# Start-up loads of a two-layer transformer kernel: tables packed, first loads redistributed over two queues, two scalings moved, ten unread products added

## The chip, the cores and the metric

The kernel runs on one NeuronCore of a Trainium2 chip as one launch. The metric is the device time of that launch in microseconds (us). Within the core, TensorE (PE) multiplies matrices, VectorE (DVE), ScalarE (ACT) and GpSimd (POOL) work on vectors, and SyncE (SP) only issues transfers. SP and ACT each have a hardware queue for transfers; what both issue is carried out by the same 16 DMA engines of the core.

## What is computed

Eight sequences of 256 tokens with 256 features pass through two layers. Only the beginning of the first layer matters here: gated linear attention, a cross attention with 77 context rows, and a mixture of eight experts.

```python
q = heads(x @ Wq, DK) * scale
k = heads(x @ Wk, DK)
v = heads(x @ Wv, DV)
gk = heads(jax.nn.log_sigmoid(x @ gk_w1 @ gk_w2 + gk_b2) / GATE_NORM, DK)
o = _gla_scan(q, k, v, gk)
g = (x @ Wg).reshape(B, L, N_HEADS, DV)
rms = o * jax.lax.rsqrt(jnp.mean(o * o, axis=-1, keepdims=True) + EPS)
o = rms * g_norm_w * (g * jax.nn.sigmoid(g))
x = _layernorm(x + o.reshape(B, L, VALUE_DIM) @ Wo)
...
x = _layernorm(x + cross_attention(x, ctx_768, Wq, bq, Wkv, bkv, Wo, bo))
x = _layernorm(x + experts(x))
```

## The kernel before

The eight sequences are worked on as four pairs. The two sequences of a pair, p = 0 and p = 1, have buffers of their own and their stages are interleaved on every engine by a hand-written table of turns, so that one sequence's products cover the other's vector work. The order of the first stages on PE is: `gla_keys` of both sequences (L1736, the low-rank gate product, 4 matmuls, and through `feat`, L1548, the query and key products, 16 matmuls each), then `gla_decay` (L1748, the second gate product, which reads `g1`, the gate product as ACT copied it out in `lowrank`, L685), then `tokens` (L1755, values and gates).

The stages behind them that matter: `zbias` on DVE (L952) adds the gate bias `a_b2`; ACT takes its log-sigmoid (L692 to L696); `sums` on DVE (L958 and on) makes the running sums. POOL's first instruction of the layer multiplies by `a_gn` (L1474).

The loads at the start are issued by `load_weight` (L444; L442 for weights of 96 rows), by `loads` for each sequence's input (L519 transposed input `xT`, L520 input `xtok`, L522 context in two parts), each raising a semaphore by 16. SP issues `a_w1`, `a_wq`, `a_wk`, the inputs of both sequences, `a_wv`, `a_wg`. ACT issues four small weights, then 23 constant tables one by one, then `a_wo` and the weights of the cross attention `x0`, all before its first arithmetic. `xT` lies in two rows of 1 KB for each partition, `a_wq` and `a_wk` in one of 2 KB, `a_wv`, `a_wg` and `a_wo` in one of 4 KB. `a_gn`, `x0_bv` and `x0_bo` are one row in memory that is read again for each of the 128 partitions.

Who waits for what: PE waits for `a_first` (seven loads, `a_w1`, `a_wq`, `a_wk`, `a_w2`, `a_b2`, `a_gn`, `x0_bq`) and, in `gla_keys`, for all four loads of its sequence (`a_in0`, `a_in1`). DVE waits for `a_first`, scales `x0_bq` (L837), waits for `a_weights` (26 loads), scales `a_gn` (L843), and only then begins the layer. ACT waits for `a_weights` behind its last issue, loads a function table (L637) and waits for the first scaling. POOL waits for everything. The semaphore `memsets` counts four constant fills on DVE (L821 to L824: `onemat`, `neghalf`, `ones`, `zeros`).

Of the kernel before, what the change touches and what calls it, by code (L numbers as in the profile page):

```python
# [15 lines left out]
P = 128  # L16
# [19 lines left out]
QR = 2  # L36
# [21 lines left out]
HIDDEN = 3  # L58
IDLE, IDLE_SPLIT, IDLE_CLIP = 96, 4, (4, 6)
# [5 lines left out]
BIG = 1e30  # L65

# [175 lines left out]
def build_program(nc, dram, out, early0, sent0, sent1, outs0, outs1):  # L242
    with ExitStack() as ctx:
# [5 lines left out]
        def S(name):  # L249
            if name not in sems:  # L250
# [4 lines left out]
        ident = sb("ident", [P, P])  # L255
        causal = sb("causal", [P, 3, P])
        headmask = sb("headmask", [P, 2])
        headrow = sb("headrow", [P, G, P], BF16)
        identb = sb("identb", [P, P], BF16)
        winmask = sb("winmask", [P, 2, P], BF16)  # L260
        tiebreak = sb("tiebreak", [P, TILES, E])
# [4 lines left out]
        r0, r1 = sb("r0", [P, KC, E]), sb("r1", [P, KC, E])  # L266
        reset_early = sb("reset_early", [P, E * EARLY])
        reset_late = sb("reset_late", [P, E * (TILES - EARLY)])
        tile_start = sb("tile_start", [P, TILES])
        tile_no = sb("tile_no", [P, QUANTA])  # L270
        base = sb("base", [P, 2, E])
        limit = sb("limit", [P, E])
        stride = sb("stride", [P, E])
        count_up = sb("count_up", [P, 2, P], BF16)
        row_no = sb("row_no", [P, 1])
        half_no = sb("half_no", [P, QR])
        row_up = sb("row_up", [P, 1])
        expert_no = sb("expert_no", [P, E])
        blocks = sb("blocks", [P, E])
        nobody = sb("nobody", [P, TILES0])  # L280
        zeros = sb("zeros", [P, D])
        always = {"ident": ident, "causal": causal, "headmask": headmask, "headrow": headrow, "identb": identb,
                  "winmask": winmask, "tiebreak": tiebreak, "r0": r0, "r1": r1, "reset_early": reset_early, "reset_late": reset_late, "tile_start": tile_start,
                  "tile_no": tile_no, "base": base, "limit": limit, "stride": stride, "count_up": count_up, "row_no": row_no, "half_no": half_no, "row_up": row_up, "nobody": nobody, "expert_no": expert_no, "blocks": blocks}
        always = {n: t[:] for n, t in always.items()}
# [149 lines left out]
        def load_weight(eng, n, signal):  # L435
            src = dram[n]
            dst = W.get(n, always.get(n))
# [16 lines left out]
        order1 = second_layer()  # L454

# [170 lines left out]
        def _(act):  # L626
            for n in ("a_w2", "a_b2", "a_gn", "x0_bq"):
                load_weight(act, n, "a_first")
            for n in always:
                load_weight(act, n, "a_weights")  # L630
            load_weight(act, "a_wo", "a_weights")
            for n in x0_names:
                if n != "x0_bq":
                    load_weight(act, n, "x0_weights")
            act.wait_ge(S("a_weights"), a_loads)
# [7 lines left out]
            def queries(p, n, c):  # L643
                act.wait_ge(S(f"h_q{p}"), c.at(n) + 1)
# [1505 lines left out]
```

## Time and profile before

| what | value |
|---|---|
| time, median of 3 runs | 1107.37 us (1106.27 to 1112.55) |
| the profiled execution | 1115.43 us, its span 1113.7 us |
| PE busy | 984.6 us, 88% of the span |
| DVE busy | 627.5 us, 56% |
| ACT busy | 430.7 us, 39% |
| first matmul | 10.72 us into the span |
| mean granted TensorE clock | 0.976 |

The span runs from the first to the last instruction of the program; 1.7 us of the profiled execution lie around it. The profiled execution is 8.1 us longer than the median of the plain runs. PE is the busiest engine, but its share is an average: the change touches the first 27 us alone.

### The profile page before, as it was taken

The numbers are of one execution on the slowest core, as the hardware profiler recorded it, in microseconds if no ns is written. First come the engines' busy times: TensorE is split into PE (matmuls) and PEld (weight loads), VectorE is DVE, ScalarE is ACT, GpSimd is POOL, SyncE is SP. The second block draws the span as 40 slices with busy tenths as digits, with TensorE's granted clock in tenths as the row PEclk, the third lists the DMA queues.
The fourth block names the chain that finished last, engine by engine and source line by source line (L and its number), as shares of the span: only waits on it lengthen the run. The fifth ranks groups of instructions, "written<-read, shape, count | busy, mean of one in ns | idle before, by whom it ended". The sixth has DMA issues, their size and how long they took to land.

```text
span 1113.7 us, 19839 instructions
## 1 busy us (share of the span) xinstructions
PE 984.6 (88%) x8068; PEld 700.8 (63%) x8068; DVE 627.5 (56%) x1470; ACT 430.7 (39%) x605; POOL 256.2 (23%) x282
## 2 busy tenths in 40 slices
PE   6889989988987899999998798979888997987897
PEld 3566666665575799997445465756465665644566
DVE  1753752663677564333434847685675759867343
ACT  1533523524534355655451164243416241641112
POOL 0310210130130233333332031212013110301662
PEclk9999999999998899999999999999999999998999
DMA  7013412310500791111113000200020010004437
GB/s 191 1 43 121 144 43 90 110 43 28 171 1 1 270 376 49 44 52 45 49 39 105 1 2 5 87 1 5 2 77 1 5 39 1 2 1 140 134 130 239
DMA packets 64234, 80.45 MB, mean 72 GB/s; under 512 B 12736, under 2 KB 57680, under 8 KB 63120
## 3 DMA queue, kind: packets, MB, share of 16 engines
q1 hardware_dynamic: 53392, 61.15, 16.5%
q0 software_dynamic: 5664, 15.47, 4.3%
q10 hardware_dynamic: 5088, 2.56, 1.0%
q8 instruction: 64, 1.05, 0.4%
q14 instruction: 26, 0.21, 0.1%
HBM read 46.13 MB, written 33.03 MB: 71 GB/s over the span
## 4 chain that ended last, share of the span: by engine, by line
PE 44%; issue 22%; DVE 18%; ACT 10%; POOL 2%; DMA 2%; SPq 1%; another core or an unknown queue 1%; ACTq 0%; POOLq 0%; DVEq 0%
PE ps L1548 8%; DVE sb_arena L895 6%; ACT sb_arena L662 6%; PE ps L1684 5%; PE ps L1755 3%; PE ps L1810 3%; DVE sb_arena L899 3%; PE ps L1704 2%; PE ps L1655 2%; DVE ps L916 2%; PE ps L2020 1%; PE ps L1884 1%; PE ps L1726 1%; PE ps L2038 1%; PE ps L1580 1%
## 5 line engine op out<-in xcount | busy, mean ns | idle before, releaser
L662 ACT ACTIVATE sb_arena<-ps 77x2048 f32<-77x2048 f32 (+1 forms) x64 | 116.5, 1878 | 28.1 <-PE ps L1637 26.8
L1548 PE MATMUL ps<-sb_arena,sb_wreg 128*128 128x256 f32 (+1 forms) x512 | 110.0, 363 | 7.7 <-issue 3.8
L1416 POOL TENSOR_TENSOR sb_arena<-sb_arena,sb_neghalf 128x2 f32<-128x2 f32 x40 | 28.4, 712 | 377.7 <-DVE sb_arena L861 377.7
L1548 PEld LDWEIGHTS ps<-sb_arena,sb_wreg 128*128 128x128 f32 (+1 forms) x512 | 87.7, 193 | 25.0 <-issue 8.7
L1884 PE MATMUL ps<-sb_arena 128*128 128x128 f32 x800 | 99.6, 279 | 3.7 <-issue 1.6
L1655 PE MATMUL ps<-sb_arena 32*77 32x256 f32 (+1 forms) x1024 | 77.5, 420 | 25.6 <-ACT sb_arena L662 14.6
L1884 PEld LDWEIGHTS ps<-sb_arena 128*128 128x128 f32 x800 | 96.3, 195 | 5.9 <-issue 3.3
L775 ACT ACTIVATE sb_arena<-sb_arena 128x1024 f32 x72 | 76.0, 1056 | 16.6 <-issue 13.7
L895 DVE TENSOR_REDUCE sb_arena<-ps 128x8 f32<-128x2048 f32 x32 | 71.0, 2283 | 3.6 <-PE ps L1613 3.6
L1655 PEld LDWEIGHTS ps<-sb_arena 32*77 32x77 f32 (+1 forms) x1024 | 44.8, 177 | 44.8 <-ACT sb_arena L662 24.8
L1493 POOL DMA_INDIRECT outs<-sb_arena,sb_idx x36 | 35.6, 988 | 136.0 <-ACT sb_arena L761 136.0
L922 DVE RECIPROCAL sb_arena<-ps 128x16 f32<-128x16 f32 x48 | 12.1, 251 | 95.4 <-PE ps L1692 95.3
L1591 PE MATMUL ps<-sb_headrow,sb_identb 128*32 128x512 bf16 (+1 forms) x234 | 60.7, 399 | 3.5 <-DVE sb_arena L899 3.5
L1684 PE MATMUL ps<-sb_arena,sb_va 77*32 77x256 f32 (+1 forms) x1024 | 59.6, 381 | 2.8 <-ACT sb_arena L662 2.1
L652 ACT ACTIVATE sb_nmTb<-ps 128x256 bf16<-128x256 f32 x24 | 9.2, 383 | 134.1 <-PE ps L1629 134.1
L1755 PE MATMUL ps<-sb_wreg,sb_arena 128*128 128x512 f32 x128 | 59.3, 624 | 0.2 <-DVE sb_arena L952 0.2
L1437 POOL TENSOR_SCALAR_AFFINE_SELECT sb_arena<-sb_arena 128x512 f32<-128x512 f32 x48 | 30.3, 660 | 125.5 <-ACT sb_arena L662 125.5
L899 DVE TENSOR_REDUCE sb_arena<-ps 128x16 f32<-128x1232 f32 x32 | 45.3, 1437 | 18.1 <-PE ps L1618 18.0
L867 DVE TENSOR_SCALAR sb_arena<-sb_arena 128x256 f32<-128x256 f32 x80 | 39.4, 534 | 22.6 <-POOL sb_arena L1416 22.3
L1684 PEld LDWEIGHTS ps<-sb_arena,sb_va 77*32 77x32 f32 (+1 forms) x1024 | 30.7, 110 | 28.2 <-ACT sb_arena L662 10.0
L1610 PE MATMUL ps<-sb_arena 32*128 32x256 f32 x512 | 36.7, 400 | 13.2 <-DVE sb_arena L895 13.2
L1895 PE MATMUL ps<-sb_arena 128*128 128x256 f32 x200 | 47.4, 380 | 0.0
(286 smaller groups left out, 1879.3 us busy)
## 6 DMA issues: line engine op xcount, KB each, us to landing
sb_arena<-in_m_w SPq DMA_DIRECT2D x8, 1536.0 KB, 9.1
sent<-sb_xres SPq DMA_DIRECT2D x32, 256.0 KB
sb_arena<-outs SPq DMA_DIRECT2D x16, 512.0 KB, 5.3
outs<-sb_zeros SPq DMA_DIRECT2D x4, 1664.0 KB, 9.5
sent<-sb_zeros SPq DMA_DIRECT2D x2, 2560.0 KB, 14.0
sb_arena<-in_m_w SPq DMA_DIRECT2D x16, 256.0 KB
early<-sb_xres SPq DMA_DIRECT2D x12, 256.0 KB, 2.9
sb_arena<-in_xT SPq DMA_DIRECT2D x8, 256.0 KB, 3.3
```

The lines of the kernel that those rows point to most:

```text
L662: nc.scalar.activation(dst, src, ACT.Exp).then_inc(S(f"h_PT{p}"), 1)
L775: nc.scalar.activation(arena[:, to:to + 1024], arena[:, bass.ds(blk * WORDS + 1024 * part, 1024)], ACT.Copy).then_inc(S(signal), 1)
L867: ins = v.tensor_scalar(dst[:, t, :], src[:, t, :], b.mv[:, t, 0:1], b.rstd[:, t:t + 1], ALU.subtract, ALU.mult)
L895: v.tensor_reduce(b.nm[:, :, u].rearrange("p (t r) -> p r t", t=NT), bank(p, 0, RT).rearrange("p r (t k) -> p r t k", t=NT), axis=AX.X, op ...
L899: v.tensor_reduce(b.nm[:, u * RT:(u + 1) * RT, :], bank(p, 0, RT)[:, :, 0:G * M].rearrange("p r (g k) -> p r g k", g=G), axis=AX.X, op=ALU ...
L1548: ins = mm(dst[:, m * cols:(m + 1) * cols], wt[0:rows, k, m * P:(m + 1) * P], src[0:rows, k, 0:cols], start=(k == 0), stop=(k == KC - 1))
L1591: ins = mm(bank(p, n)[low:P, first:], identb[:, low:P], headrow[:, :, :].rearrange("p g k -> p (g k)")[:, first:], start=True, stop=True, ...
L1655: ins = mm(bank(p, r)[0:c.keys, a * L:(a + 1) * L], key, b.q[rows_of(r), u // 2 if c.selfattn else u, :], start=(a == 0), stop=False, skip ...
L1684: ins = mm(bank(p, 2 + i)[rows_of(r), (g % 2) * L:(g % 2 + 1) * L], b.va[0:c.keys, kt, g * RT + r, :], b.PT[0:c.keys, g, first:first + L], ...
L1755: ins = mm(bank(p, 2 + t), b.xT[:, k, t * P:(t + 1) * P], W[wt][:, k, :], start=(k == 0), stop=(k == KC - 1))
L1884: ins = mm(to[:, m * P:(m + 1) * P], w[:, k, m * P:(m + 1) * P], slots0[j % 2].xT[:, k, :], start=(k == 0), stop=(k == KC - 1))
L1895: ins = mm(bank(1, 3)[:, 0:D], slots0[p].hT[:, m, :], work["w3"][:, m, :], start=(m == 0), stop=(m == MC - 1))
```

## The change

1. The 23 constant tables become two arrays, `tables_f` (19 of type f32, 928 columns) and `tables_b` (four of type bf16, 1152 columns), packed on the host. Each is one load; the kernel works on views of them.
2. Six loads come first and PE waits for them alone: `a_w1` and `xT` of both sequences on SP, `a_wq`, `a_wk` and `a_w2` on ACT. That is 528 KB on each queue. `gla_keys` of the first pair no longer waits for `xtok` and the context.
3. Behind them SP issues `a_wg`, the other inputs and the `x0` weights; ACT issues `a_wv`, `a_b2`, `tables_f`, `a_wo`, `tables_b`, `x0_bq`, `a_gn` and then goes on without waiting for a load. `a_weights` is now four loads (`a_wg`, `a_wv`, `a_b2`, `tables_f`).
4. The scalings of `x0_bq` and `a_gn` move behind the first `zbias` of p = 1, and DVE waits there for `x0_weights`. ACT waits for them (`rescaled`) only in the first `queries`.
5. Ahead of its wait for the first loads, PE runs ten products of 512 bf16 columns on `onemat` and `ones` into a bank that nobody reads.

```diff
+TABLES_F = {"ident": (P,), "causal": (3, P), "headmask": (2,), "tiebreak": (TILES, E), "r0": (KC, E), "r1": (KC, E), "reset_early": (E * EARLY,),
...
-        first_loads = 16 * 7
-        a_loads = 16 * (3 + len(always))
-        x0_loads = 16 * (len(x0_names) - 1 + 2)
+        first_loads = 16 * 6
+        a_loads = 16 * 4
+        x0_loads = 16 * (len(x0_names) + 2 + 3)
...
-                    sp.dma_start(bf.xT, dram["xT"][b1, :, :, :].rearrange("a k p t -> (a p) k t")).then_inc(S(f"a_in{p}"), 16)
+                    if n:
+                        sp.dma_start(bf.xT, dram["xT"][b1, :, :, :].rearrange("a k p t -> (a p) k t")).then_inc(S(f"a_in{p}"), 16)
...
-            for n in ("a_w1", "a_wq", "a_wk"):
-                load_weight(sp, n, "a_first")
+            load_weight(sp, "a_w1", "a_first")
+            for p in range(2):
+                sp.dma_start(bufs[p].xT, dram["xT"][p:p + 1, :, :, :].rearrange("a k p t -> (a p) k t")).then_inc(S("a_first"), 16)
+            load_weight(sp, "a_wg", "a_weights")
             for p in range(2):
                 loads(p, 0, True)
-            for n in ("a_wv", "a_wg"):
-                load_weight(sp, n, "a_weights")
+            for n in x0_names:
+                if n != "x0_bq":
+                    load_weight(sp, n, "x0_weights")
...
-            for n in ("a_w2", "a_b2", "a_gn", "x0_bq"):
+            for n in ("a_wq", "a_wk", "a_w2"):
                 load_weight(act, n, "a_first")
-            for n in always:
-                load_weight(act, n, "a_weights")
-            load_weight(act, "a_wo", "a_weights")
-            for n in x0_names:
-                if n != "x0_bq":
-                    load_weight(act, n, "x0_weights")
-            act.wait_ge(S("a_weights"), a_loads)
+            load_weight(act, "a_wv", "a_weights")
+            load_weight(act, "a_b2", "a_weights")
+            act.dma_start(tables_f[:, :], dram["tables_f"]).then_inc(S("a_weights"), 16)
+            load_weight(act, "a_wo", "x0_weights")
+            act.dma_start(tables_b[:, :], dram["tables_b"]).then_inc(S("x0_weights"), 16)
+            for n in ("x0_bq", "a_gn"):
+                load_weight(act, n, "x0_weights")
...
+                if c is X0 and n == 0:
+                    act.wait_ge(S("rescaled"), 1)
...
-            dve.wait_ge(S("a_first"), first_loads)
-            scale_bias(["x0_bq"], "rescaled")
             dve.wait_ge(S("a_weights"), a_loads)
-            v.tensor_scalar(W["a_gn"], W["a_gn"], 0.5, None, ALU.mult).then_inc(S("rescaled"), 1)
...
+                if n == 0 and p == 1:
+                    dve.wait_ge(S("x0_weights"), x0_loads)
+                    scale_bias(["x0_bq"], "rescaled")
+                    v.tensor_scalar(W["a_gn"], W["a_gn"], 0.5, None, ALU.mult).then_inc(S("rescaled"), 1)
...
-                pe.wait_ge(S(f"a_in{p}"), 64 * (n + 1))
+                if n:
+                    pe.wait_ge(S(f"a_in{p}"), loaded(p, n))
...
+            pe.wait_ge(S("memsets"), 3)
+            for _ in range(WARM):
+                mm(bank(1, 3), onemat[:, :].bitcast(BF16)[:, 0:P], ones[:, :].bitcast(BF16), start=True, stop=True)
             pe.wait_ge(S("a_first"), first_loads)
```

In the following lists a row is a line of the kernel, an operation, its tiles and its size; `sb_wreg<-in_a_wq` is the load of the weight `a_wq`, `in_a_w` stands for `a_w1` or `a_w2`, `in_a_b` for `a_b2`, `in_x_bq` for `x0_bq`, `in_x` for `xtok`. SP's queue at the beginning of the program, before:

```order
L444 DMA sb_wreg<-in_a_w 128x32
L444 DMA sb_wreg<-in_a_wq 128x512
L444 DMA sb_wreg<-in_a_wk 128x512
L519 DMA sb_arena<-in_xT 128x2x256
L520 DMA sb_arena<-in_x 128x2x256
L522 DMA sb_arena<-in_ctxT 96x77 x2
L519 DMA sb_arena<-in_xT 128x2x256
L520 DMA sb_arena<-in_x 128x2x256
L522 DMA sb_arena<-in_ctxT 96x77 x2
L444 DMA sb_wreg<-in_a_wv 128x1024
L444 DMA sb_wreg<-in_a_wg 128x1024
```

And now:

```order
L443 DMA sb_wreg<-in_a_w 128x32
L531 DMA sb_arena<-in_xT 128x2x256 x2
L443 DMA sb_wreg<-in_a_wg 128x1024
L524 DMA sb_arena<-in_x 128x2x256
L526 DMA sb_arena<-in_ctxT 96x77 x2
L524 DMA sb_arena<-in_x 128x2x256
L526 DMA sb_arena<-in_ctxT 96x77 x2
L443 DMA sb_wreg<-in_x_wq 128x512
L441 DMA sb_wreg<-in_x_wk 96x256 x2
L441 DMA sb_wreg<-in_x_wv 96x256 x2
L443 DMA sb_wreg<-in_x_wo 128x512
```

Both transposed inputs moved ahead of everything but `a_w1`; the query and key weights left this queue.

ACT's queue at the beginning of the program, before (the first of 34 loads):

```order
L444 DMA sb_wreg<-in_a_w 16x256
L444 DMA sb_wreg<-in_a_b 128x2
L444 DMA sb_wreg<-in_a_gn 128x128
L444 DMA sb_wreg<-in_x_bq 128x2
L444 DMA sb_ident<-in_ident 128x128
L444 DMA sb_causal<-in_causal 128x384
L444 DMA sb_headmask<-in_headmask 128x2
```

And now, all ten of them, with the first arithmetic behind:

```order
L443 DMA sb_wreg<-in_a_wq 128x512
L443 DMA sb_wreg<-in_a_wk 128x512
L443 DMA sb_wreg<-in_a_w 16x256
L443 DMA sb_wreg<-in_a_wv 128x1024
L443 DMA sb_wreg<-in_a_b 128x2
L638 DMA sb_tables_f<-in_tables_f 128x928
L443 DMA sb_wreg<-in_a_wo 128x1024
L640 DMA sb_tables_b<-in_tables_b 128x1152
L443 DMA sb_wreg<-in_x_bq 128x2
L443 DMA sb_wreg<-in_a_gn 128x128
L644 ACT_TABLE_LOAD
L694 ACTIVATE sb_arena<-ps 16x256 x2
```

The queue is 24 loads shorter, its first loads are large ones, and `a_gn` went from the third place to the last.

DVE at the beginning of the layer, before:

```order
L837 TENSOR_SCALAR sb_wreg<-sb_wreg 128x2
L843 TENSOR_SCALAR sb_wreg<-sb_wreg 128x128
L952 TENSOR_SCALAR sb_arena<-ps,sb_wreg 128x256 x4
L958 SCALAR_TENSOR_TENSOR sb_arena<-sb_arena 128x512
L962 SCALAR_TENSOR_TENSOR sb_arena<-sb_ones,sb_arena 128x256 x2
```

And now:

```order
L956 TENSOR_SCALAR sb_arena<-ps,sb_wreg 128x256 x4
L844 TENSOR_SCALAR sb_wreg<-sb_wreg 128x2
L961 TENSOR_SCALAR sb_wreg<-sb_wreg 128x128
L966 SCALAR_TENSOR_TENSOR sb_arena<-sb_arena 128x512
L970 SCALAR_TENSOR_TENSOR sb_arena<-sb_ones,sb_arena 128x256 x2
```

The two scalings, with their wait, went from ahead of the gate biases to between these and the running sums.

## Rows read from the trace of the kernel before

**Rows 1.** Chain that ended last, in order of time, first 75 us: start, us, what.

```profile
3.69 6.90 DMA sb_arena<-in_ctxT
10.72 1.86 PE ps L1736 x4
12.59 5.63 PE ps L1548 x16
18.22 0.97 PE ps L1736 x4
19.19 3.65 PE ps L1548 x16
22.84 1.07 PE ps L1748 x4
```

**Rows 2.** Timeline, first 30 us: start, us, engine, line, operation [idle before, releaser].

```profile
1.08 0.27 DVE L823 MEMSET sb_ones<- 128x256 f32 x1
...
3.18 2.07 SPq L522 DMA_DIRECT2D sb_arena<-in_ctxT  x2
...
3.70 1.57 ACTq L444 DMA_DIRECT2D sb_headmask<-in_headmask  x1
...
8.44 0.17 DVE L837 TENSOR_SCALAR sb_wreg<-sb_wreg 128x2 f32<-128x2 f32 x1 [5.12 <-DMA sb_wreg<-in_x_bq]
...
20.07 0.23 DVE L843 TENSOR_SCALAR sb_wreg<-sb_wreg 128x128 f32<-128x128 f32 x1 [11.46 <-DMA sb_wreg<-in_a_wo]
...
20.91 1.28 ACT L637 ACT_TABLE_LOAD   x1 [20.91 <-DMA sb_wreg<-in_a_wo]
22.20 0.64 ACT L685 ACTIVATE sb_arena<-ps 16x256 f32<-16x256 f32 x2
...
23.93 1.74 DVE L952 TENSOR_SCALAR sb_arena<-ps,sb_wreg 128x256 f32<-128x256 f32 x4 [3.64 <-PE ps L1748]
...
26.92 0.69 DVE L958 SCALAR_TENSOR_TENSOR sb_arena<-sb_arena 128x512 f32<-128x512 f32 x1 [1.25 <-ACT sb_arena L696]
```

**Rows 3.** Stretches: bounds and length; busy us (count) by engine; PEclk, DMA share, GB/s.

```profile
0.00:3.00 3.00, 0.00 (x0) 0.00 (x0) 2.04 (x14) 0.00 (x0) 0.18 (x4) 1.00 0.29 34
3.00:4.36 1.36, 0.00 (x0) 0.00 (x0) 0.32 (x3) 0.00 (x0) 0.00 (x0) 1.00 0.97 310
4.36:5.50 1.14, 0.00 (x0) 0.00 (x0) 0.00 (x0) 0.00 (x0) 0.00 (x0) 1.00 0.43 91
5.50:7.00 1.50, 0.00 (x0) 0.00 (x0) 0.00 (x0) 0.00 (x0) 0.00 (x0) 1.00 0.69 222
7.00:8.00 1.00, 0.00 (x0) 0.00 (x0) 0.00 (x0) 0.00 (x0) 0.00 (x0) 1.00 1.00 305
8.00:10.50 2.50, 0.00 (x0) 0.00 (x0) 0.17 (x1) 0.00 (x0) 0.00 (x0) 1.00 1.13 353
...
22.40:24.70 2.30, 2.30 (x11) 1.44 (x9) 0.77 (x2) 1.72 (x3) 0.00 (x0) 1.00 0.67 117
```

**Rows 4.** DMA queues from 2.5 to 4.5 us (q1 is SP's, q10 ACT's): packets, MB, share.

```profile
q1 hardware_dynamic: 240, 0.45, 75.7%
q10 hardware_dynamic: 202, 0.03, 10.2%
```

**Rows 5.** Stretches, line L1548 alone: PE busy (count), PEld busy (count), PEclk, DMA share, GB/s.

```profile
12.60:16.00 3.40, 3.40 (x8) 2.77 (x9) 1.00 0.83 214
19.20:22.60 3.40, 3.40 (x16) 2.87 (x16) 1.00 1.09 300
```

**Rows 6.** Stretches late in the kernel, PE mostly idle in the first; columns as in rows 3.

```profile
337.41:340.82 3.41, 1.50 (x33) 1.00 (x30) 2.76 (x5) 0.00 (x0) 0.00 (x0) 1.00 0.00 0
340.84:344.23 3.39, 2.92 (x18) 1.47 (x20) 3.32 (x12) 0.38 (x1) 0.00 (x0) 0.50 0.01 2
```

**Rows 7.** The page's group of bf16 products: busy us, mean ns of one.

```profile
L1591 PE MATMUL ps<-sb_headrow,sb_identb 128*32 128x512 bf16 (+1 forms) x234 | 60.7, 399 | 3.5 <-DVE sb_arena L899 3.5
```

**Rows 8.** All DMA packets from 0 to 26 us.

```profile
DMA packets 7344, 5.32 MB, mean 205 GB/s; under 512 B 3872, under 2 KB 6448, under 8 KB 7344
```

More of the change, by code:

```diff
@@ L58 @@
 HIDDEN = 3
+WARM = 10
 IDLE, IDLE_SPLIT, IDLE_CLIP = 96, 4, (4, 6)
@@ L65 @@
 BIG = 1e30
+TABLES_F = {"ident": (P,), "causal": (3, P), "headmask": (2,), "tiebreak": (TILES, E), "r0": (KC, E), "r1": (KC, E), "reset_early": (E * EARLY,),
+            "reset_late": (E * (TILES - EARLY),), "tile_start": (TILES,), "tile_no": (QUANTA,), "base": (2, E), "limit": (E,), "stride": (E,),
+            "row_no": (1,), "half_no": (QR,), "row_up": (1,), "nobody": (TILES0,), "expert_no": (E,), "blocks": (E,)}
+TABLES_B = {"headrow": (G, P), "identb": (P,), "winmask": (2, P), "count_up": (2, P)}
 class Attn:
@@ L252, in S @@
             return sems[name]
[L255 to L261, printed above, removed]
         onemat = sb("onemat", [P, P])
@@ L265, in build_program @@
         tick = sb("tick", [P, 1])
[L266 to L275, printed above, removed]
@@ L285, in build_program, with tables @@
-        always = {n: t[:] for n, t in always.items()}
+        zeros = sb("zeros", [P, D])
+        def tables(name, dtype, shapes):
+            whole = sb(name, [P, sum(int(np.prod(dims)) for dims in shapes.values())], dtype)
+            got, off = {}, 0
+            for n, dims in shapes.items():
+                v = whole[:, off:off + int(np.prod(dims))]
+                got[n] = v.rearrange("p (a b) -> p a b", a=dims[0]) if len(dims) == 2 else v
+                off += int(np.prod(dims))
+            return whole, got
@@ new lines, in build_program @@
+        tables_f, of_f = tables("tables_f", F32, TABLES_F)
+        tables_b, of_b = tables("tables_b", BF16, TABLES_B)
+        ident, causal, headmask, tiebreak, r0, r1 = (of_f[n] for n in ("ident", "causal", "headmask", "tiebreak", "r0", "r1"))
+        reset_early, reset_late, tile_start, tile_no = (of_f[n] for n in ("reset_early", "reset_late", "tile_start", "tile_no"))
+        base, limit, stride, row_no, half_no, row_up = (of_f[n] for n in ("base", "limit", "stride", "row_no", "half_no", "row_up"))
@@ L288, in build_program @@
+        nobody, expert_no, blocks = (of_f[n] for n in ("nobody", "expert_no", "blocks"))
+        headrow, identb, winmask, count_up = (of_b[n] for n in ("headrow", "identb", "winmask", "count_up"))
         xres = sb("xres", [P, TILES, D])
@@ L436, in load_weight @@
             src = dram[n]
-            dst = W.get(n, always.get(n))
+            dst = W[n]
             if n[-2:] in ("bv", "bo") or n == "a_gn":
@@ L454, in build_program, with loaded @@
         order1 = second_layer()
+        def loaded(p, n):
+            return 64 * (n + 1) - 16
         def rows_of(r):
@@ L1560, in project_k @@
                         pe.wait_ge(S(f"gla_dve{p}"), GLA_DVE.done("y", n))
-                        pe.wait_ge(S(f"a_in{p}"), 64 * (n + 1))
+                        pe.wait_ge(S(f"a_in{p}"), loaded(p, n))
                     else:
-                        pe.wait_ge(S(f"a_in{p}"), 64 * PAIRS + 32 * (n + 1))
+                        pe.wait_ge(S(f"a_in{p}"), loaded(p, PAIRS - 1) + 32 * (n + 1))
                     ins = feat(bank(p, 0), W[f"{c.name}_wk"], b.ctxT, CC, M)
@@ L1731, in gla_keys @@
                 b = bufs[p]
-                pe.wait_ge(S(f"a_in{p}"), 64 * (n + 1))
+                if n:
+                    pe.wait_ge(S(f"a_in{p}"), loaded(p, n))
                 if n:
@@ L2136 @@
     d["nobody"] = (PICKS + CODE + P * (np.arange(TILES0)[None] % TILES1) + r[:, None]).astype(np.float32)
+    for n, names, dt in (("tables_f", TABLES_F, np.float32), ("tables_b", TABLES_B, bf)):
+        d[n] = np.concatenate([np.asarray(d.pop(x), dt).reshape(P, -1) for x in names], 1)
     nc = bacc.Bacc("TRN2", target_bir_lowering=False, num_devices=1)
```

9 lines of the change are left out of this document (removed).

## The prediction

> **What bounds the kernel now.** First I read the chain that ended last, in order of time. It begins with a load: PE waits for the context of sequence 0, which is issued at 3.69 us and takes 6.90 us, and its first product starts at 10.72 [rows 1]. From there the chain is PE alone until the second gate product begins at 22.84: for each sequence four low-rank products and sixteen for queries and keys. So the first 22.8 us are transfers, then 12.1 us of products, and the rest of the kernel hangs behind them.
>
> Next the two sets of key products. They are the same work, yet the first takes 1.86 + 5.63 = 7.49 us and the second 0.97 + 3.65 = 4.62 us [rows 1]. In two stretches of 3.40 us, line L1548 has 8 matmuls early and 16 later [rows 5]: TensorE runs at its lower level of 1.2 GHz first and at 2.4 GHz afterwards. (The column PEclk reads 1.00 in both, since the trace has no clock record that early; the counts decide.) That half-speed start costs 7.49 - 4.62 = 2.9 us.
>
> Then who else could bound this part. ACT stands in its queue of loads until 20.91, loads its table for 1.28 us and copies `g1` at 22.20 for both sequences [rows 2]; PE needs them at 22.84 and has just finished. ACT would become the bound if only PE came earlier; the change shortens its queue too. DVE is free of its loads at 20.07 + 0.23 us and idles until 23.93 [rows 2].
>
> Last the transfers. They move 34 GB/s up to 3.00 us, then 310, then only 91 from 4.36 to 5.50 and 222 up to 7.00, and 305 and 353 GB/s after that [rows 3]. In the weak stretch two issues hang, one on SP (2.07 us for two) and one on ACT (1.57 us) [rows 2]. The loads on the way then are `a_wk` on SP and `a_gn` on ACT, which reads one row of memory 128 times. A second weak stretch, 117 GB/s from 22.40 to 24.70 [rows 3], has `x0_bv` and `x0_bo`, the same kind of load. I take it, as an inference, that these repeated reads make both. The change puts `a_gn` last on ACT, and `x0_bv`, `x0_bo` last on SP.
>
> **The change part by part.** *First loads.* Summing the stretches [rows 3], before has moved 0.10 MB at 3.00 us and 2.15 MB at 10.50. After, PE waits for 1.056 MB. The lower end: nothing else moves meanwhile and the rate from 3.00 us on is 353 GB/s, so 3.0 + 0.954/0.353 = 5.7 us. The split is even in bytes and not in packets. I take 7.2, a little behind the middle of 7.0, because ACT issues `a_wv` and `tables_f` only in fourth and sixth place, so the first loads have a lead, and because a load ends with its slowest engine. With the 0.13 us from landing to product (10.59 to 10.72 [rows 1]) PE starts at 7.3: 3.4 us earlier, bounds 2.3 to 4.9.
>
> The Trainium skill (DMA: Bandwidth & Descriptors, Queues, rings and completion order) says that each engine goes round the queues that have work and switches only after a whole packet. By that rule alone the upper end, 8.3 us, would be the answer; the 240 against 202 packets are a little milder than it.
>
> *Ten products.* They start when `ones` is filled, at 1.08 + 0.27 = 1.35, say 1.5 us. The group of bf16 products of 512 columns has 60.7 us / 234 = 0.26 us each [rows 7], mostly at the upper level; twice that at the lower. So ten end between 4.1 and 6.7 us. Nothing else is on PE then, so they cost nothing unless the loads land before 6.7. What they can give is between 0 and the whole 2.9 us. From their end to 7.3 PE idles about one to two us, and idling loses the level: a stretch with PE busy 1.50 of 3.41 us is followed by one at granted clock 0.50 [rows 6]. I take 1.0, a third.
>
> The Trainium skill (TensorE: Matmul & The Clock Gate, What's actually happening) says that the slow clock is the default and that activity releases it. By it, ten products that run straight into the keys would save all of the 2.9 us, the sum would be 1.9 us better, and the gap behind them is what takes it away.
>
> *Waits taken off, ACT's queue.* Before, 34 loads are issued and waited for by 20.91 us [rows 2], at most 0.61 us for each; ten then take at most 6.2 us. With the table's 1.28 us ACT is ready at about 7.5, or 9 with a hang like the 1.57 us. It copies the first `g1` then, the second when that is there, some 5.6 us after PE's start, at 13; PE wants them at 22.84 - 4.4 = 18.4. No cost. `a_b2` is needed first, at 23.93 - 4.4 = 19.5 us. What `a_weights` counts is 1.5 MB behind the first 1.06, and even with a half MB of other inputs between, that is 3.0 + 3.0/0.353 = 11.5 us. No wait.
>
> *Scalings.* On DVE the gate biases end at 23.93 + 1.74 = 25.67, and the sums start at 26.92, after 1.25 us of waiting for ACT [rows 2]. The two scalings (0.17 + 0.23 us) fit into that. The new wait is for all the `x0` weights. All loads are 5.32 MB [rows 8]: at 353 GB/s they end at 3.0 + 5.2/0.353 = 17.8; the two repeated rows of 0.26 MB at 117 GB/s instead add 1.5, so 19.3. DVE arrives at 25.67 - 4.4 = 21.3. Hidden, 2.0 us in hand and 0.85 more ahead of the sums. Queued behind that wait are the sums of both sequences, then ACT's decays and PE's scores. POOL waits for the scalings too, but works first on the gates, which come behind the sums.
>
> *Packed tables.* Fewer and longer packets, no path of their own. Zero.
>
> Sum: 3.4 + 1.0 = 4.4 us, against the profiled 1115.43 gives 1111.0. Behind the gate product everything follows by semaphores, so the gain should reach the end. The profiled execution is 8.1 us over the median of the plain runs; the difference carries over, so 1107.37 - 4.4 = 1103.0 us.
>
> **The rivals.** *Loads by their own bytes.* If ACT's later loads do not get in between, PE starts at 5.8 to 6.7 (the ten products must be over), say 6.2, without a gap, and most of the half-speed start goes: 4.5 + 2.6 = 7.1 us, 1100.3. For it: the order in each queue. Against: the packet counts [rows 4].
>
> *Turn-taking in full.* PE starts at 8.4, and after a gap of two us or more the level is lost: 2.3 + 0.2 = 2.5 us, 1104.9. For it: the packet counts. Against: ACT's later issue.
>
> *The weak stretch stays.* If it is not the repeated reads but the start itself that slows the transfers, the rates of before hold: 1.98 MB are reached at 8.0 + 0.72/0.353 = 10.0 us, PE starts at 10.2 and gains 0.5 + 0.2: 1106.7. The change then doesn't do what it says.
>
> *DVE held by the cross-attention weights.* This one ends slower. If the last of them lands after 22.1, each us is lost at the sums; before, the last transfers run up to 24.7 [rows 3]; ending there would cost 2.6 and leave 1.8. From 26.5 us the kernel is slower than before, and over 0.5% slower from 32: 1113. Nothing in the trace moves that slowly.
>
> **How the numbers follow.** Forecast 0.40, own bytes 0.28, turn-taking 0.18, weak stretch 0.11, DVE held 0.03. A difference of 0.5%, 5.5 us, is about what a measurement can tell here from no change. The forecast's 4.4 us is below it; with its bounds, 2.3 to 7.8, I give a fifth of its 0.40 to over 5.5. Faster: 0.28 + 0.08 = 0.36. Slower: 0.03. Within: 0.61. The range goes from the own-bytes case with its whole gain, 4.9 + 2.9 = 7.8 or 1099.6, to the weak stretch's 1106.7 and half a us of spread, 1107.2.
>
> **What would show it.** First key product at 7.3 us (6 to 8.5) instead of 10.72. The rate above 300 GB/s from 3 to 7 us; a hole like the 91 would speak for the weak stretch. The ten products from 1.5 to about 6 us, then a gap; the first sixteen products in 3.65 us if the level held and 5.6 if not. Second gate product at 18.4. On DVE no wait longer than 0.2 us ahead of the scalings. The prediction is wrong if PE waits behind the keys for ACT, or if the gain at the second gate product is not there in the end.

## The result and the profile after

The changed kernel takes 1107.88 us in the median of 19 executions (1104.74 to 1113.84). The kernel before, executed beside it, has 1112.55 us in the median of 19, the first three among them. The ratio is 0.9956, with a 95% interval of 0.9937 to 0.9975: 4.7 us less by the medians, about as much as was forecast (4.4), and within the 0.5% of no measurable change that had the chance of 0.61. The time itself, forecast at 1103.0 in a range of 1099.6 to 1107.2, lies 0.7 us above that range. One execution among all those of the kernels below, one of eleven of the split by packets, took 1956.11 us: that kernel's median includes it (1105.44 without), ratio and fit do not.

The chain that ended last in the changed kernel, in order of time (start us, us, what; `L1745` and `L1556` are the key and query products that were `L1736` and `L1548`, `L1757` the second gate product, `L1764` the value products):

```profile
1.75 5.90 DMA sb_arena<-in_xT
...
7.69 1.68 PE ps L1745 x4
9.37 4.64 PE ps L1556 x16
14.01 0.97 PE ps L1745 x4
14.98 3.65 PE ps L1556 x16
18.63 1.07 PE ps L1757 x4
...
20.83 8.82 PE ps L1764 x16
```

Against [rows 1] the first product starts 3.0 us earlier, the first twenty take 6.32 us instead of 7.49, and the second gate product starts 4.2 us earlier, where 4.4 had been forecast. The last row took some of this away again. Sixteen value products run for 8.82 us here; in the first trace of before they ran for 7.12.

Stretches of the changed kernel, with the columns of [rows 3]:

```profile
0.00:3.00 3.00, 1.59 (x4) 0.58 (x5) 2.04 (x14) 0.00 (x0) 0.19 (x4) 1.00 0.34 93
3.00:4.36 1.36, 1.36 (x4) 0.45 (x3) 0.32 (x3) 0.00 (x0) 0.00 (x0) 1.00 0.96 347
4.36:5.50 1.14, 0.90 (x4) 0.25 (x2) 0.00 (x0) 0.00 (x0) 0.00 (x0) 1.00 1.19 327
5.50:7.00 1.50, 0.00 (x0) 0.00 (x0) 0.00 (x0) 1.18 (x1) 0.00 (x0) 1.00 0.95 290
7.00:8.00 1.00, 0.31 (x2) 0.20 (x3) 0.00 (x0) 0.10 (x1) 0.00 (x0) 0.97 1.00 386
8.00:10.50 2.50, 2.50 (x7) 1.21 (x6) 0.00 (x0) 0.37 (x1) 0.00 (x0) 0.50 1.04 402
```

The weak stretch is gone: 327 and 290 GB/s stand where [rows 3] had 91 and 222. PE is busy with the ten products up to 5.3, idle until 7.7, and then works at a granted clock of 0.50, its lower level of 1.2 GHz.

The rows of its timeline for the moved steps (start, us, engine, line, operation [idle before, releaser]):

```profile
1.41 3.85 PE L1878 MATMUL ps<-sb_ones,sb_onemat 128*128 128x512 bf16 x10 [1.41 <-DVE sb_ones L830]
...
5.82 1.28 ACT L644 ACT_TABLE_LOAD   x1 [5.82 <-issue]
...
15.02 0.37 ACT L694 ACTIVATE sb_arena<-ps 16x256 f32<-16x256 f32 x1 [5.24 <-PE ps L1745]
...
19.81 1.66 DVE L956 TENSOR_SCALAR sb_arena<-ps,sb_wreg 128x256 f32<-128x256 f32 x4 [16.50 <-PE ps L1757]
...
21.39 0.15 DVE L844 TENSOR_SCALAR sb_wreg<-sb_wreg 128x2 f32<-128x2 f32 x1
21.45 0.22 DVE L961 TENSOR_SCALAR sb_wreg<-sb_wreg 128x128 f32<-128x128 f32 x1
22.80 0.69 DVE L966 SCALAR_TENSOR_TENSOR sb_arena<-sb_arena 128x512 f32<-128x512 f32 x1 [1.12 <-ACT sb_arena L705]
```

ACT is through with its queue at 5.8, has its table at 7.1 and copies the second `g1` at 15.02, 3.6 us before PE wants it. The two scalings begin on DVE without a wait, inside the time in which it waits for ACT anyway.

### The profile page after: what moved, and what is told of

It reads as the page before. It is cut to its first block, busy times and chain, and to the rows that moved or that the text cites. A ratio compares the mean times of both kernels' runs of the same rounds, so it can differ in the third digit from the quotient of the medians.

```text
span 1103.3 us, 19821 instructions
## 1 busy us (share of the span) xinstructions
PE 980.4 (89%) x8061; PEld 699.7 (63%) x8078; DVE 628.0 (57%) x1470; ACT 431.0 (39%) x605; POOL 255.3 (23%) x282
## 4 chain that ended last, share of the span: by engine, by line
PE 60%; DVE 20%; ACT 11%; issue 5%; POOL 2%; DMA 2%; ACTq 0%; DVEq 0%; SPq 0%; POOLq 0%
PE ps L1556 8%; PE ps L1896 7%; DVE sb_arena L899 6%; ACT sb_arena L671 6%; PE ps L1692 5%; PE ps L1924 4%; PE ps L1907 3%; PE ps L1764 3%; PE ps L1819 3%; DVE sb_arena L903 3%; PE ps L1712 2%; PE ps L2032 2%; PE ps L1944 2%; PE ps L1663 2%; DVE ps L920 2%
## 5 line engine op out<-in xcount | busy, mean ns | idle before, releaser
L1556 PE MATMUL ps<-sb_arena,sb_wreg 128*128 128x256 f32 (+1 forms) x512 | 109.1, 361 | 7.7 <-issue 3.8
L1556 PEld LDWEIGHTS ps<-sb_arena,sb_wreg 128*128 128x128 f32 (+1 forms) x512 | 87.2, 192 | 24.5 <-issue 8.7
L1663 PE MATMUL ps<-sb_arena 32*77 32x256 f32 (+1 forms) x1024 | 75.1, 409 | 26.2 <-ACT sb_arena L671 15.1
L1599 PE MATMUL ps<-sb_tables_b 128*32 128x512 bf16 (+1 forms) x217 | 55.6, 393 | 6.6 <-DVE sb_arena L903 5.5
L1764 PE MATMUL ps<-sb_wreg,sb_arena 128*128 128x512 f32 x128 | 59.3, 624 | 0.3 <-DVE sb_arena L956 0.3
```

Source lines behind the costliest of these rows:

```text
L1556: ins = mm(dst[:, m * cols:(m + 1) * cols], wt[0:rows, k, m * P:(m + 1) * P], src[0:rows, k, 0:cols], start=(k == 0), stop=(k == KC - 1))
L1599: ins = mm(bank(p, n)[low:P, first:], identb[:, low:P], headrow[:, :, :].rearrange("p g k -> p (g k)")[:, first:], start=True, stop=True, ...
L1663: ins = mm(bank(p, r)[0:c.keys, a * L:(a + 1) * L], key, b.q[rows_of(r), u // 2 if c.selfattn else u, :], start=(a == 0), stop=False, skip ...
L1764: ins = mm(bank(p, 2 + t), b.xT[:, k, t * P:(t + 1) * P], W[wt][:, k, :], start=(k == 0), stop=(k == KC - 1))
```

## The experiments

The times, as far as they were taken over several executions. The last column comes from one straight-line fit of time against mean granted clock, with a common slope, through 172 executions of these eight kernels (those executed once and profiled included): 0.01 of clock goes with 6.7 us. It gives each kernel's time at a clock of 0.975, with a standard error of 0.2 to 0.4. It is a model: what a kernel gains by raising its own mean clock does not show in this column.

| kernel | executions | median us | ratio to before | 95% interval | at clock 0.975 |
|---|---|---|---|---|---|
| before | 67 | 1112.88 | | | 1112.9 |
| changed, first set | 19 | 1107.88 | 0.9956 | 0.9937 to 0.9975 | 1108.3 (both sets) |
| changed, again | 12 | 1108.2 | 0.9979 | 0.9956 to 1.0001 | |
| first loads not split | 12 | 1111.55 | 0.9989 | 0.9967 to 1.0010 | 1110.8 |
| without the ten products | 12 | 1108.61 | 0.9948 | 0.9924 to 0.9972 | 1109.0 |
| tables one by one | 12 | 1106.96 | 0.9959 | 0.9935 to 0.9982 | 1108.6 |
| scalings early again | 12 | 1109.9 | 0.9973 | 0.9949 to 0.9997 | 1109.5 |
| split by packets | 11 | 1105.55 | 0.9931 | 0.9906 to 0.9955 | 1105.3 |
| the same, with fill | 12 | 1106.15 | 0.9926 | 0.9903 to 0.9949 | 1106.2 |

**What keeps the first product at 7.7?** In *held*, ACT waits for the six first loads before it issues any more.

```diff
             for n in ("a_wq", "a_wk", "a_w2"):
                 load_weight(act, n, "a_first")
+            act.wait_ge(S("a_first"), first_loads)
```

> The changed kernel, but ACT waits for the six first loads before it issues anything behind its own three of them. Turn-taking theory (the two queues share an engine packet by packet, so ACT's later 4 KB packets slow SP's 1 KB ones): only 1.06 MB are ahead, which the changed kernel's own rates pass by about 5.3 us, so the first key product starts between 5.4 and 6.4 us instead of 7.69. Rival (the last input is late for a reason of its own, slow engines or SP's queue alone): it stays between 7.4 and 7.9.

Its chain:

```profile
1.75 4.56 DMA sb_arena<-in_xT
...
6.35 1.04 PE ps L1746 x4
7.38 3.65 PE ps L1557 x16
...
15.65 1.07 PE ps L1758 x4
...
17.86 8.82 PE ps L1765 x16
```

The same load lands 1.34 us earlier, so ACT's later loads had been in its way. And now the first sixteen query and key products take 3.65 us, the upper level: the ten products end 1.1 us ahead of the keys here, 2.4 us ahead in the changed kernel. The second gate product starts 7.2 us earlier than in the first trace of before. Yet the one time taken is 1110.32 us, beside 1111.12 of before. 1.7 us of the gain go at once in the value products. Its mean granted clock was 0.972, that of this execution of before 0.976; one execution of each does not tell what became of the rest.

**The repeated row.** In *early_gn* `a_gn`, one row of memory read for 128 partitions, stands first on ACT's queue.

```diff
+            load_weight(act, "a_gn", "x0_weights")
             for n in ("a_wq", "a_wk", "a_w2"):
                 load_weight(act, n, "a_first")
...
-            for n in ("x0_bq", "a_gn"):
+            for n in ("x0_bq",):
```

> The changed kernel, but a_gn, one row of memory read 128 times, is the first load on ACT's queue instead of the last. Theory that repeated reads make the weak stretch: a stretch of a microsecond below 200 GB/s returns between 2.5 and 6 us, and the first key product starts at 8.6 us or later. Rival (the start itself was slow, or the many small loads were): its 64 KB cost 0.2 us, first key product at 7.5 to 8.1.

The second and third stretch of that kernel, columns as above:

```profile
3.00:4.36 1.36, 1.36 (x4) 0.45 (x3) 0.32 (x3) 0.00 (x0) 0.00 (x0) 1.00 0.46 132
4.36:5.50 1.14, 1.14 (x4) 0.30 (x2) 0.00 (x0) 0.00 (x0) 0.00 (x0) 1.00 0.95 319
```

132 GB/s instead of 347: the hole moves with the load, and the first product starts at 8.56. So the load of `a_gn` makes the weak stretch of [rows 3]. That it is the repeated reading, and not its short rows of 512 bytes, is argued and not shown: `ident`, with rows as short but each its own, landed at 8.11 us in before, and from 7.00 to 8.00 us the rate was 305 GB/s [rows 3]. The first product comes just under the 8.6 expected, between the 7.69 and 8.76 of two traces of the changed kernel, so the price of the hole can't be read from it. Beside the first of these, 0.29 MB less are moved in the hole, and the 396 GB/s from 5.50 to 7.00 us and 417 up to 8.00 make up for some 0.19 of them.

**The split.** In *unsplit*, `a_wq` and `a_wk` are back on SP's queue.

```diff
-            load_weight(sp, "a_w1", "a_first")
+            for n in ("a_w1", "a_wq", "a_wk"):
+                load_weight(sp, n, "a_first")
...
-            for n in ("a_wq", "a_wk", "a_w2"):
+            for n in ("a_w2",):
                 load_weight(act, n, "a_first")
```

> The changed kernel, but a_wq and a_wk go back to SP's queue behind a_w1; ACT's queue has only a_w2 of the first loads. The bytes that PE waits for are the same 1.06 MB. Turn-taking theory: SP now has 896 packets to pass and ACT may pass as many, all that it has, 1.9 MB; about 2.9 MB are moved before the last input, first key product at 9.8 to 10.6 us. Rival (bytes decide, the split only saves issue time): 7.7 to 8.6.

> The changed kernel with a_wq and a_wk back on SP's queue. Theory: the split is the term that carries the gain; without it the first key product starts at 10.8 to 11.3, the second gate product at 21.9 to 22.9, where before has it, and the time is 0.0 to 0.2% under before. Rival: the gain comes from the packed tables, the fewer packets and the ten products; then the time is 0.3 to 0.5% under before, as that of the changed kernel.

The chain of the first of the two:

```profile
2.67 8.37 DMA sb_arena<-in_xT
11.08 1.89 PE ps L1746 x4
...
22.40 1.07 PE ps L1758 x4
```

With all the rest of the change in place the keys start at 11.08 (11.19 in the second trace), later than in before and than the 9.8 to 10.6 of the theory. The single time was 1109.24 us; over several executions it is 0.9989 of before's, its interval on both sides of 1. The second expectation held (keys at 10.8 to 11.3, second gate product at 22.40 and 22.04). Without the split the time is 3.5 us longer than the changed kernel's 1108.09 by the medians and 2.6 at equal clock, with an error of 0.4: the split carries the larger part of the gain. The 1.3 us that remain by the medians (2.1 at equal clock) have no place that these traces show.

**Two queues, equal packets.** *Balanced* exchanges `xT` of sequence 1 for `a_wk` between the queues and puts `a_b2`, which is small, ahead of `a_wv`: for the six loads 512 packets on SP's queue and 400 on ACT's, 528 with `a_b2` behind them, where the change has 640 and 272.

```diff
-            for p in range(2):
-                sp.dma_start(bufs[p].xT, ...)
+            sp.dma_start(bufs[0].xT, ...)
+            load_weight(sp, "a_wk", "a_first")
             load_weight(sp, "a_wg", "a_weights")
...
-            for n in ("a_wq", "a_wk", "a_w2"):
-                load_weight(act, n, "a_first")
-            load_weight(act, "a_wv", "a_weights")
+            load_weight(act, "a_wq", "a_first")
+            act.dma_start(bufs[1].xT, ...)
+            load_weight(act, "a_w2", "a_first")
             load_weight(act, "a_b2", "a_weights")
+            load_weight(act, "a_wv", "a_weights")
```

> The changed kernel with a_wk and the second sequence's transposed input exchanged between the queues, and a_b2 ahead of a_wv: the same bytes on each queue, but now 512 packets on SP against 528 on ACT ahead of the first 4 KB packet. Turn-taking theory: about 1.06 to 1.2 MB are moved before the last of the six lands; first key product at 5.5 to 6.4 us (7.69 in the changed kernel), the gap behind the ten products nearly closed, the first twenty key products in 4.6 to 5.2 us and the second gate product at 15 to 16.5. Rival (the place in the queue matters, not the packets): 7.2 or later.

> The first six loads split by packets (512 on SP's queue, 528 on ACT's) in place of by bytes (640 and 272 at 128 partitions each). Theory: it was the queues' turn-taking by packets that kept the changed kernel's first key product at 7.7; here it starts at 6.2 to 6.7, the products of the first stage run on at the full level, the second gate product starts at 15.9 to 16.5, the value products take 7.1 us, and the time is 2 to 5 us under that of the changed kernel, 0.6 to 1.0% under before. Rival: the early gain is given back later to stretches at the half level, as it was in the run with the first loads held (5.4 us at the values, 5.3 at the end, but 0.8 us in the time); then the time is within 1.5 us of the changed kernel's, 0.3 to 0.6% under before.

The chain of the first trace:

```profile
1.74 4.69 DMA sb_wreg<-in_a_wk
...
6.47 1.40 PE ps L1746 x4
7.87 3.65 PE ps L1557 x16
...
16.14 1.07 PE ps L1758 x4
...
18.34 7.12 PE ps L1765 x16
```

And its rows on DVE:

```profile
17.32 1.66 DVE L957 TENSOR_SCALAR sb_arena<-ps,sb_wreg 128x256 f32<-128x256 f32 x4 [14.01 <-PE ps L1758]
19.89 0.17 DVE L845 TENSOR_SCALAR sb_wreg<-sb_wreg 128x2 f32<-128x2 f32 x1 [0.91 <-DMA sb_wreg<-in_x_bo]
```

The first twenty products take 5.06 us, the second gate product starts 6.7 us earlier than in before, and this one execution takes 1101.0 us beside 1114.58. Here the new wait for the `x0` weights shows for the first time, 0.91 us in front of the scalings. The second trace starts its keys at 7.41, later than either theory had it (5.5 to 6.4, then 6.2 to 6.7) and where the rival of the place in the queue had it (7.2 or later), but at the upper level from the first product on:

```profile
7.41 1.04 PE ps L1746 x4
8.44 3.65 PE ps L1557 x16
...
16.71 1.07 PE ps L1758 x4
...
18.91 8.82 PE ps L1765 x16
```

With the 7.49 of *balanced_fill*, which loads alike, three traces start at 6.47 to 7.49. Five traces of kernels with the first loads of the change (*noten* and *scale_early* included) start at 7.69 to 8.76, 8.3 on the average. So the exchange brings the start forward; it changes the packets and the places in the queues together, and no run separates the two.

Over several executions the time is 0.9931 of before's, some 7 us less by the medians: clearly better than before. It is 2.5 us under the 1108.09 of the changed kernel's 31 executions, and 3.0 at equal clock, with an error of 0.5; but the two kernels' intervals against before overlap (0.9906 to 0.9955, 0.9937 to 0.9975). A gain over the changed kernel is likely, but smaller than the single 1101.0 suggested.

**The ten products.** *Noten* has `WARM = 0`; *before_ten* is the kernel before with ten such products ahead of its first loads' wait and nothing else.

> The changed kernel without its ten unread products. Theory (the gap behind the products loses the clock level again, so they save only part of the half-speed start): first key product unchanged at 7.5 to 7.9 us; the first twenty key products take 7.2 to 7.6 us, as before (7.49), instead of 6.32, so the second gate product starts about 1.2 us later than 18.63, at 19.6 to 20.2. Rival (the products are worth the whole 2.9 us or nothing): 21 or later, or 18.6.

> The changed kernel without the ten products. By the forecast's term of 1.0 us the time is 0.04 to 0.13% longer than that of the changed kernel, 0.3 to 0.4% under before, and the second gate product starts at 19.0 to 19.8. Rival: the level that the ten products raise is lost again ahead of the keys or behind them, so that they bring nothing in the time: 0.4 to 0.5% under before, as with them, or more.

> The kernel before, with the ten unread products ahead of its wait and nothing else. Theory: they end by 5.7 us, PE then idles until its first key product at 10.5 to 10.9, the level falls in between, and the first twenty key products take 6.0 to 7.5 us; the second gate product at 21.5 to 22.9 (22.84 before). Rival (the products alone carry the gain): the first twenty in 4.7 us and the second gate product by 20.2.

Without them the keys start at 8.17 and 8.41, the first twenty take 6.63 and 6.81 us (7.2 to 7.6 had been expected), the second gate product starts at 19.42 and 19.84, and the time is 0.9948 of before's, no longer than with them. The changed kernel's two traces have 6.32 and 7.18 us with the products: no gain can be seen there. At equal clock they are worth 0.7 us, with an error of 0.4. In *before_ten* (1112.81 beside 1114.58, one execution of each) the first twenty products take some 6.1 us (7.5 and 6.5 in two traces of before), and then PE waits for ACT. What PE waited for there from 5 to 25 us (engine, line, releaser: us in total, times, longest):

```profile
PE ps L1736 <- DMA sb_arena<-in_ctxT: 4.7, 1, 4.7
PE ps L1748 <- ACT sb_arena L685: 0.6, 1, 0.6
```

Its second gate product starts at 21.87, in the two traces of before at 22.84 and 22.00. So with ACT's long queue hardly anything could be won at that place by faster keys alone.

**The tables.** *Unpacked* loads its 23 tables one by one.

```diff
...
-            act.dma_start(tables_f[:, :], dram["tables_f"]).then_inc(S("a_weights"), 16)
+            for n in TABLES_F:
+                act.dma_start(of_f[n], dram[n]).then_inc(S("a_weights"), 16)
...
-            act.dma_start(tables_b[:, :], dram["tables_b"]).then_inc(S("x0_weights"), 16)
+            for n in TABLES_B:
+                act.dma_start(of_b[n], dram[n]).then_inc(S("x0_weights"), 16)
```

> The changed kernel, but the 23 tables are loaded one by one, in the same two places of ACT's queue. Theory (packing is off the path): first key product at 6.8 to 7.7 us, since small tables take fewer bytes in ACT's turns; ACT is through its 31 loads at 15 to 17 us, copies the gate products by 18.3, and the second gate product starts at 18.4 to 19. Rival (packing is what frees ACT or the gate biases): ACT comes after 19 us, or DVE waits for a_weights beyond 20, and the second gate product or the first values come 1 us or more later than in the changed kernel (18.63 and 20.83).

> The changed kernel with its 23 tables loaded one by one. The forecast gave the packing nothing. By the single look, where the second gate product started 0.76 us later, it is worth 0.5 to 1.0 us: 0.05 to 0.1% longer than the changed kernel, 0.3 to 0.4% under before; ACT's copies of g1 end less than 0.5 us ahead of the second gate product. Rival, the forecast's: no difference from the changed kernel in the start of the first key product beyond the 1.1 us by which two traces of that kernel differ.

ACT in the second trace:

```profile
16.61 1.28 ACT L646 ACT_TABLE_LOAD   x1 [16.61 <-issue]
17.91 0.64 ACT L696 ACTIVATE sb_arena<-ps 16x256 f32<-16x256 f32 x2
```

ACT's copies end at 18.55, half a microsecond before PE starts the second gate product at 19.05. The first trace had the keys at 8.44, 0.75 later than in the changed kernel, which the first expectation had excluded; the second trace has 8.05, and the time is 0.9959 of before's. Packing brings nothing that can be told here, but an earlier start of the keys by more than half a microsecond would make ACT the bound without it.

**The scalings.** In *scale_early* they stand ahead of the gate biases again, and the wait for the `x0` weights with them.

```diff
+            dve.wait_ge(S("x0_weights"), x0_loads)
+            scale_bias(["x0_bq"], "rescaled")
+            v.tensor_scalar(W["a_gn"], W["a_gn"], 0.5, None, ALU.mult).then_inc(S("rescaled"), 1)
             dve.wait_ge(S("a_weights"), a_loads)
...
-                if n == 0 and p == 1:
-                    dve.wait_ge(S("x0_weights"), x0_loads)
-                    scale_bias(["x0_bq"], "rescaled")
-                    v.tensor_scalar(W["a_gn"], W["a_gn"], 0.5, None, ALU.mult).then_inc(S("rescaled"), 1)
```

> The changed kernel with the scalings, and DVE's wait for the x0 weights, ahead of the gate biases again. The last of these loads lands at 19.8 to 20.7, the scalings take 0.4, and the gate biases began at 19.8 to 21.7 in the two traces of the changed kernel: they begin 0.0 to 1.0 us later here at most, and the time is within 1 us of the changed kernel's, 0.3 to 0.5% under before. Rival: the wait at this place holds DVE, ACT's decays and PE behind it by 1 us and more, and over 1 us of the gain is gone in the time.

Its rows on DVE:

```profile
20.19 0.17 DVE L844 TENSOR_SCALAR sb_wreg<-sb_wreg 128x2 f32<-128x2 f32 x1 [16.87 <-DMA sb_wreg<-in_x_bo]
20.26 0.22 DVE L849 TENSOR_SCALAR sb_wreg<-sb_wreg 128x128 f32<-128x128 f32 x1
21.42 1.66 DVE L959 TENSOR_SCALAR sb_arena<-ps,sb_wreg 128x256 f32<-128x256 f32 x4 [0.94 <-PE ps L1756]
```

The scalings end 0.94 us before PE is there, so in this execution they cost nothing. The median is 1.8 us above the changed kernel's pooled 1108.09, and 1.3 at equal clock, with an error of 0.4; the intervals overlap widely (0.9949 to 0.9997). With PE 1.6 us earlier, as in the first trace of the changed kernel, the wait would show. A cost in the time is possible, but no trace shows where.

**The value products: a cost of the change?** In the first traces of the changed kernel, *held*, *early_gn*, *unsplit*, *unpacked*, *noten* and *before_ten* the value products took 8.7 to 8.8 us, in those of before and *balanced* 7.12, so two kernels fill the time behind the second gate product with three unread products, and the changed kernel and the one before were executed again.

```diff
                 ins.then_inc(S(f"gla_pe{p}"), 1)
+                if n == 0 and p == 1:
+                    for _ in range(3):
+                        mm(bank(0, 2), onemat[:, :].bitcast(BF16)[:, 0:P], ones[:, :].bitcast(BF16), start=True, stop=True)
```

> The kernel of the run held (ACT holds its later loads back; first key product 6.35, second gate product 15.65, its sixteen value products 8.82 us at half speed), with three unread full-size products behind the second gate product of the second sequence. Theory (PE's level falls there because the gate products use 16 of 128 rows, with a wait behind them): the level holds, the sixteen value products take 7.1 to 7.5 us, and the products themselves cost 0.3 to 0.6 us. Rival (the level falls there whatever PE does): 8.8 us again, and 0.3 to 0.6 us lost.

> The split by packets, and three unread bf16 products of 128x512 behind the second gate product, ahead of the value products. Theory: they cover part of the time in which PE waits for the gate there; the sixteen value products take 7.1 us at the full level in every run, for 0.0 to 0.6 us that the fill adds ahead of them: the time is within 2 us of the split by packets alone. Rival: the fill moves the half-level stretch to a later place in the program, and the time is that of the changed kernel.

> The changed kernel as it stands, again and timed. If what its first trace showed belongs to the program, the first key product starts at 7.4 to 8.0 us, the first twenty take 6.0 to 6.6, the second gate product starts at 18.3 to 19.0 and the sixteen value products behind it run at 8.7 to 8.9 us on a half-level clock; the time is 0.2 to 0.7% under that of before. Rival: the half-level stretch on the value products was chance; then they take 7.1 us here, and the 4.1 us won at the second gate product are kept behind them.

> The kernel of before, another trace. If its start belongs to the program, the first key product starts at 10.4 to 11.0 us, the first twenty take 7.3 to 7.7, the second gate product starts at 22.5 to 23.1 and the value products take 7.1. Rival: the value products fall on a half-level stretch in some executions of before as well; then they take 8.8 here, and the 1.7 us that the changed kernel gave back at this place are no cost of the change.

The chain of *held_fill* behind the second gate product:

```profile
16.16 1.92 PE ps L1758 x8
...
18.08 0.75 PE ps L1762 x3
18.83 6.88 PE ps L1768 x16
```

With the fill the value products run at the upper level (6.88 us in *balanced_fill* too), and *held_fill* took 1102.58 us in its one execution beside 1114.58 of before. But the timed *balanced_fill* has 1106.15 us, the split alone 1105.55: what it holds there is not found in the time. The two repetitions say why. The changed kernel, again, its chain:

```profile
1.75 6.97 DMA sb_arena<-in_xT
...
8.76 1.89 PE ps L1745 x4
10.65 5.29 PE ps L1556 x16
...
20.56 1.07 PE ps L1757 x4
...
22.76 7.12 PE ps L1764 x16
```

And the kernel before, again, its chain from ACT's copies on:

```profile
21.58 0.38 ACT sb_arena L685
...
22.00 1.14 PE ps L1748 x4
24.19 8.82 PE ps L1755 x16
```

It is the other way round here: before has its value products at 8.82 us, the changed kernel at 7.12. My theory that the 1.7 us are a cost of the change is refuted. Without the fill the value products ran at the lower level in 11 of 16 traces, of both kernels, and at the upper in five, behind the same gate products of 16 rows; so the reason that the expectation of *held_fill* gave, those rows, is not shown. Which stretches run at the lower level differs from execution to execution. The start differs too: 7.69 and 8.76 us in one and the same kernel.

## Why the forecast was off

**The step that failed is the last one:** "The profiled execution is 8.1 us over the median of the plain runs; the difference carries over, so 1107.37 - 4.4 = 1103.0". I took the 8.1 us for the price of profiling. No price of that size shows: the profiled execution of the changed kernel took 1105.3 us, 2.6 below its own median, and those of the seven other timed sets in the table lie from 0.7 below to 5.0 above theirs. Of before's 19 executions the lowest two, 1106.27 and 1107.37, are among the first three, and the profiled one, 1115.43, lay on the other side. Over the 67 executions for which a clock is listed before spreads from 1105.32 to 1120.16 us, along with the granted clock: 1105.32 at a mean clock of 0.985, 1120.16 at 0.967. So the base was the term that was mis-sized: 1107.37 from three executions, 1112.55 from 19. From 1112.55 the same 4.4 us lead to 1108.15, 0.3 us from what was measured. The range had half a microsecond for all spread. The profiled execution taken as one more of four would have moved the base up to 1110.4, their mean, and so the forecast to 1106.0.

**The size was right in sum, not in its parts; that the sum came out is in part luck.** *First loads, 3.4 us, PE at 7.3:* the two traces have 7.69 and 8.76, before 10.72 and 10.50, so 2.4 us on the average (2.3 with the five traces named above). The upper bound of 8.3 us for the landing did not hold either: 8.72 the second time. The rival of turn-taking in full (start 8.4, 2.5 us, chance 0.18) had this term best. That ACT's later loads get in between is shown: *held* takes them away and starts at 6.35 (6.85 in *held_fill*). That packets decide is supported by *balanced*, which makes them nearly equal and starts at 6.47 and 7.41. Up to the landings at 7.65 and 8.72 us ACT's queue had passed 467 and 621 packets, where turn-taking in full allows 640, and SP's 755 and 886. The Trainium skill (DMA: Bandwidth & Descriptors, Queues, rings and completion order) has each engine go round its queues packet by packet; by the 640 against 272 packets that put the landing at 8.3, and the 7.65 and 8.72 us here lie on either side of it.

*The rival of own bytes* (start 6.2, and most of the half-speed start gone) describes *held* and *balanced*, not the changed kernel. *The weak stretch stays* is out: 327 and 290 GB/s, and *early_gn* brings it back by one load. *DVE held* did not occur: no wait in front of the scalings.

*Ten products, 1.0 us:* the first pair of traces seems to bear it out, 7.49 - 6.32 = 1.2, but each end of this difference is one draw. The second trace of before took 6.46 us for the first twenty without any such products, so the half-speed start cost 1.8 us there and not 2.9, and the second of the changed kernel took 7.18 (8.76 to 15.94) with them; *noten* has 6.63 and 6.81. So these traces do not show the 1.0, nor does the time tell it from nothing. The reason given for so little, the gap ahead of the keys, fits: 2.4 and 2.9 us of idle PE in the two traces, and a granted clock of 0.50 behind it in the first; with 0.6 to 1.6 us of gap in *balanced* the first sixteen query and key products took 3.65 us. The Trainium skill (TensorE: Matmul & The Clock Gate, What's actually happening), by which activity releases the slow clock, would have them save the whole 2.9 us where they run into the keys; in *balanced*, with a short gap left, the first twenty took 5.06 and 4.68 us against 6.63 and 6.81 in *noten*, which agrees in direction, though no run took the products out of *balanced*.

*ACT, tables, `x0` weights at no cost:* right. ACT was ready at 7.1 (forecast 7.5 to 9), the copies came at 15.02 (13), the last `x0` weights landed at 19.8 us (19.3) and DVE came by at 21.39 (21.3).

*"The gain should reach the end":* it seems to, with something added to it that was not forecast. At the second gate product it was 4.2 us in the first pair of traces, 22.00 - 20.56 = 1.4 in the second, some 2.8 on the average, and 4.7 at the end by the medians, 4.6 at equal clock. With the loads unsplit the two averages are 0.2 and 2.1 us, with the split by packets 6.0 and 7.6: between these kernels the time follows the start of the second gate product, and 1.6 to 1.9 us come on top in all three (1.1 in *noten* and *unpacked*). These have no known place. From 30 us on, the only steps of DVE and ACT in which all fifteen traces of the changed kernel and its variants differ from all three of before and *before_ten* lie between 395 and 442 us, and they are worth 0.28 us. Behind the start, stretches at the lower level that fall differently in each execution move single times by more than the whole gain.

## What to carry to other kernels

When early loads are split over two queues, count packets as well as bytes, count what stands behind them on the shorter queue, and put loads that repeat one row at the end. Products that only raise the clock should end close to the real ones: with 0.6 to 1.6 us between them the first sixteen query and key products took 3.65 us here, with 2.2 to 3.1 us 4.3 to 5.3, and without such products 4.8 and 5.0 in *noten*. And a forecast of half a per cent needs the spread of the kernel it starts from: three executions and a profile that differ by 9 us are four draws, not a level and a surcharge.

## What the runs showed of the hardware

One load that reads a row for 128 partitions, early on a queue, went with 132 GB/s on both queues together from 3.00 to 4.36 us, where the changed kernel had 347. Two executions of the same program can differ by 1.1 us in when the same first load lands (7.65 and 8.72). And mean granted clocks of 0.967 to 0.985 in one kernel went with 15 us of its time, more than any part of this change.
